# First layer norm's subtraction and scaling moved from VectorE to GpSimd, as two whole-tile operations

### Which function is being tuned?

```python
def _layernorm(x, w, b):
    mu = jnp.mean(x, axis=-1, keepdims=True)
    var = jnp.var(x, axis=-1, keepdims=True)
    return (x - mu) * jax.lax.rsqrt(var + EPS) * w + b
...
xn = _modulate(_layernorm(x, ln1_w, ln1_b), shift_a, scale_a)
q, k, v = xn @ wq + bq, xn @ wk + bk, xn @ wv + bv      # then split into heads
scores = jnp.einsum('bhqd,bhkd->bhqk', q, k) / math.sqrt(hd)
out = jnp.einsum('bhqk,bhkd->bhqd', jax.nn.softmax(scores, axis=-1), v)
x = x + (out @ wo + bo)
xn = _modulate(_layernorm(x, ln2_w, ln2_b), shift_f, scale_f)
x = x + (gelu(xn @ w1 + b1) @ w2 + b2)
```

### What was edited?

For batches 1 to 7 the subtraction of the mean and the multiplication by the inverse root are no longer four VectorE instructions of 128x256 with both operations in each. GpSimd does them over all four pieces at once, the subtraction and then the multiplication, 128x1024 each, between its split of q (n = 2) and of k (n = 3). Batch 0 and the second layer norm keep the VectorE form. A wait of GpSimd for the last normalisation, in the last batch, goes away.

```diff
@@ gpsimd
+            def normalise(b):
+
+                wait(pool, rstd_ok, b + 1)
+                wait(pool, x_turned, 2 * b)
+                wait(pool, x1_ok, 2 * b - 4)
+                pool.tensor_tensor(xhat[:, :, :], resid[:, one(b), :, :].rearrange("p b t d -> p (b t) d"),
+                                   mean_var[:, :, 0:1].to_broadcast([P, T, D]), ALU.subtract).then_inc(centred_ok, 1)
+                wait(pool, centred_ok, b)
+                pool.tensor_tensor(xhat[:, :, :], xhat[:, :, :], rstd[:, :, None].to_broadcast([P, T, D]),
+                                   ALU.mult).then_inc(xhat_ok, 1)
+
             def batch(i):
                 if live(i + 1, B):
                     inverse_root(i + 1, stats_ok, var_eps_ok, rstd_ok)
-                elif live(i, B):
-                    wait(pool, xhat_ok, B)
                 if live(i, B):
                     split_qk(i, 2)
+                if live(i + 1, B):
+                    normalise(i + 1)
+                if live(i, B):
                     split_qk(i, 3)
...
@@ vector
                                 mean_variance(i + 1, stats_ok)
-                            if g == 0 and t >= TILES - T:
-                                normalise(i + 1, (t - TILES + T,), rstd_ok, x_turned, xhat_ok)
                             if (g, t) == (1, 0):
                                 bias_columns(i + 1)
```

More of the change, by code:

```diff
@@ L160, in cond_transformer_block @@
         var_eps_ok, rstd_ok, resid_ok, v_ok = sem("var_eps_ok"), sem("rstd_ok"), sem("resid_ok"), sem("v_ok")
-        qk_lo_ok, qk_hi_ok = sem("qk_lo_ok"), sem("qk_hi_ok")
+        qk_lo_ok, qk_hi_ok, centred_ok = sem("qk_lo_ok"), sem("qk_hi_ok"), sem("centred_ok")
         bn2_ok, stats2_ok, xhat2_ok = sem("bn2_ok"), sem("stats2_ok"), sem("xhat2_ok")
```

### What did one profiled run look like?

One profiled execution on the slowest core, in us unless ns is written; L12 is line 12 of the kernel. 1 busy time (PEld: TensorE's weight loads), 2 busy tenths in 40 slices (PEclk: granted clock), 3 DMA queues, 4 the chain that ended last, 5 costly groups with the idle time before them and its releaser, 6 DMA issues.

```text
span 749.8 us, 14206 instructions
## 1 busy us (share of the span) xinstructions
PE 708.9 (95%) x4320; PEld 441.9 (59%) x4320; DVE 509.4 (68%) x965; ACT 447.0 (60%) x830; POOL 247.7 (33%) x220
## 2 busy tenths in 40 slices
PE   8899989999999999999999999999899999999997
PEld 7766434445454454444544444444358999999996
DVE  4266688888888878888888888778523555355510
ACT  2201677766766776776677777677774545445452
POOL 2741204204123221330421412130033666556653
PEclk9655799999999999999999999999999999999999
DMA  9412331122211221122211222121000000000001
GB/s 309 114 46 54 122 78 45 45 60 62 51 43 48 56 66 44 43 54 63 54 43 46 60 57 51 43 61 27 3 1 1 29 29 0 28 28 28 28 1 57
DMA packets 25144, 38.95 MB, mean 52 GB/s; under 512 B 6646, under 2 KB 10012, under 8 KB 25116
## 3 DMA queue, kind: packets, MB, share of 16 engines
q1 hardware_dynamic: 22876, 32.82, 17.0%
q10 hardware_dynamic: 2240, 5.77, 1.9%
HBM read 8.67 MB, written 4.19 MB: 17 GB/s over the span
## 4 chain that ended last, share of the span: by engine, by line
PE 78%; DVE 10%; issue 4%; ACT 4%; SPq 1%; POOL 1%; DMA 1%; DVEq 1%; ACTq 0%
PE pv L897 13%; PE shifted L924 13%; PE work L824 13%; PE scores L824 12%; PE scores L909 7%; PE shifted L1088 6%; DVE neg_max L728 5%; PE pv L1088 3%; PE scores L1088 3%; ACT probs L471 3%; PE turn L886 2%; DVE xhat L583 2%; PE work L864 1%; PE pv L966 1%; SPq L296 1%
## 5 line engine op out<-in xcount | busy, mean ns | idle before, releaser
L728 DVE TENSOR_REDUCE neg_max<-scores 128x1 f32<-128x512 f32 x512 | 330.1, 680 | 91.7 <-PE scores L909 90.4
L471 ACT ACTIVATE probs<-shifted 128x512 f32<-128x512 f32 x496 | 271.9, 598 | 95.5 <-PE shifted L924 91.9
L924 PE MATMUL shifted<-q_stack,k_stack 50*128 50x512 f32 x496 | 199.4, 465 | 16.7 <-ACT probs L471 15.7
L909 PE MATMUL scores<-k_stack,q_stack 48*128 48x512 f32 x512 | 197.3, 473 | 8.2 <-DVE neg_max L728 4.9
L924 PEld LDWEIGHTS shifted<-q_stack,k_stack 50*128 50x128 f32 x496 | 81.4, 186 | 153.6 <-ACT probs L471 135.0
L897 PE MATMUL pv<-probs,v_ones 128*32 128x512 f32 x1024 | 137.2, 608 | 1.5 <-ACT probs L471 1.5
L407 POOL TENSOR_TENSOR q_stack<-probs,q_stack 128x512 fp32r<-128x512 f32 x64 | 82.8, 1298 | 99.8 <-ACT probs L547 94.7
L544 ACT ACTIVATE q_stack<-scores,b_now 128x512 fp32r<-128x512 f32 x64 | 44.1, 690 | 87.0 <-PE scores L824 86.9
L909 PEld LDWEIGHTS scores<-k_stack,q_stack 48*128 48x128 f32 x512 | 80.5, 192 | 21.9 <-DVE neg_max L728 14.8
L583 DVE TENSOR_SCALAR xhat<-resid,mean_var,rstd 128x256 f32 (+1 forms) x64 | 64.7, 1045 | 24.3 <-POOL rstd L330 24.3
L328 POOL TENSOR_TENSOR rstd<-mean_var,eps 128x4 f32<-128x4 f32 x16 | 3.2, 201 | 165.9 <-DVE mean_var L574 165.9
(11 more groups left out here) (169 smaller groups left out, 1169.5 us busy)
## 6 DMA issues: line engine op xcount, KB each, us to landing
q_stack<-q_hi SPq DMA_DIRECT2D x128, 64.0 KB, 2.3
k_stack<-k_hi SPq DMA_DIRECT2D x128, 64.0 KB, 2.2
q_stack<-q_lo SPq DMA_DIRECT2D x64, 64.0 KB, 2.2
k_stack<-k_lo SPq DMA_DIRECT2D x64, 64.0 KB, 2.2
out_dram<-resid ACTq DMA_DIRECT2D x8, 512.0 KB, 2.6
probs<-in_L_cond_w_dram SPq DMA_DIRECT2D x2, 1024.0 KB, 10.4
resid<-in_x_dram SPq DMA_DIRECT2D x1, 2048.0 KB, 7.8
resid<-in_x_dram SPq DMA_DIRECT2D x1, 1536.0 KB, 16.5
```

What stands on the lines that cost most here:

```text
L471: act.activation(probs[:, kt % 2, h, :], ring[t % len(ring)][:, :], ACT.Exp, scale=float(HD) ** -0.5).then_inc(exp_ok, 1)
L728: dve.tensor_reduce(neg_max[:, g % 2, col:col + 1], scores[bank_of(TILES * g + t)][:, :], AX.X, ALU.max, negate=True).then_inc(max_ok, 1)
L909: pe.matmul(scores[bank_of(n)][:, :], q_stack[rows, g, pair, P * qt:P * qt + P], k_stack[rows, g, pair, :], start=True, stop=True).then_in ...
L924: pe.matmul(ring[t % len(ring)][:, :], k_stack[rows, slot, pair, P * kt:P * kt + P], q_stack[rows, slot, pair, :], start=True, stop=True). ...
```

### What were the times without the change?

| | |
|---|---|
| time, median of 3 runs | 753.75 us (750.86 to 755.26) |
| profiled execution, its own time | 751.6 us |
| span of its profile | 749.8 us |
| TensorE matmul busy | 708.9 us, 95% |
| VectorE busy | 509.4 us, 68% |
| ScalarE busy | 447.0 us, 60% |
| GpSimd busy | 247.7 us, 33% |
| chain of work that ended last | TensorE 78%, VectorE 10%, issue 4%, ScalarE 4% |
| VectorE line 583 (normalise, both layer norms), 64 times | 64.7 us busy |

### What did the forecast say?

The prediction took TensorE to set the attention's pace, except where VectorE falls behind with the maxima once a batch. Removing that stall, 7 x 1.15 = 8 us, gave a forecast of 746 us, between 741.5 and 751.5.

### What happened to the run time?

Change in run time: -0.78%.

| | before | after |
|---|---|---|
| time, median of 17 runs each | 752.38 us (750.86 to 755.26) | 746.70 us (743.72 to 756.51) |
| ratio | | 0.9922, 95% interval 0.9905 to 0.9939 |
| span of the profile (own time of that run) | 749.8 us (751.6) | 744.4 us (746.4) |
| from one batch's transpose at (1, 8) to the next, steady | 61.5 us | 60.3 us |

The kernel is 5.7 us faster, 0.8%. One of the 17 runs after, 756.51 us, was disturbed; the medians here count every run, the ratios leave such a run out.

What follows compares the result with a forecast made beforehand.

Steps and rivals of the forecast that it cites:

- The stall of 1.15 us a batch: From unit 0 into unit 1, TensorE waits about 1.15 us for VectorE's late maximum; the change removes this.
- That the rest of VectorE's time would give nothing: Removing about 4 us of VectorE work a batch gains nothing beyond the stall, since VectorE is otherwise ahead of TensorE.
- Seven batches: In the attention, the stall goes away in seven batches: 7 x 1.15 = 8 us gained.
- GpSimd's two operations: After splitting q, two 128x1024 operations at 2.43 us each, leaving some 7 us to spare before TensorE's transpose.
- The copy of the q and k biases as the way to a slower kernel: At (1, 0) VectorE's copy waits up to 2.43 us for GpSimd; reaching TensorE fully, 763 us; chance of slower 0.08.
- That the projection of v behind it hides the rest: Behind (1, 0), TensorE's projection of v was thought to hide most of the bias copy's wait of up to 2.43 us.

### Why was the prediction right, and where its sizes were off?

**The main cause.** Before, once a batch, the last of VectorE's four normalising instructions took 1.88 us in place of 0.40 us: it ended 0.15 us behind a bias addition of 2.43 us on GpSimd that was in progress when it began. The maximum behind it came late, and TensorE, which sets the pace, stood for 1.2 us. The change takes those instructions off VectorE, a steady batch goes from 61.5 to 60.3 us, and the kernel from 752.4 to 746.7 us. That the wait is the cause, and not the work, was shown by the kernel before with the bias addition alone moved later: VectorE kept all four instructions, the last took 0.40 us, the batch took 60.3 us, and the kernel 747.0 us against 752.1 us. The Trainium skill, page "SBUF — State Buffer", section "Who interferes with whom", says that VectorE's copies and tensor-scalar operations can, where their operands allow it, take the port pair that it shares with GpSimd, and then wait for a whole GpSimd instruction that began first, and that a reduction does not. The trace agrees: three of the four instructions waited and ended 0.15 us behind a GpSimd instruction, in the changed kernel the small copy of the q and k biases waited and ended 0.03 us behind one, while the 512 maxima all took 0.65 to 0.69 us.

**The stall of 1.15 us a batch.** The prediction read it from the distances between TensorE's groups of value products, 4.17 and then 5.12 us. Right: the longer one fell to 3.95 us, 1.17 us less.

**That the rest of VectorE's time would give nothing.** The four instructions took about 4 us a batch, and the prediction counted the stall alone. Right: in the kernel before with the bias addition moved later all four were still there, two of them still waited (0.89 and 0.85 us), and its batch was as short as with the change.

**Seven batches.** The prediction multiplied the stall by seven, 8 us. This factor was too large: six batches gain. In the first batch TensorE runs at a granted clock of 0.50 (stretch of 50 to 60 us of the profile before) and is itself what VectorE waits for; a piece of 2.62 us there delayed no batch. With the bias addition moved, the time between the first two transposes of normalised tiles stayed the same, 52.48 us before and 52.53 us then, both at a mean granted clock of 0.61. The later stretches gave 6 x 1.18 = 7.1 us: from the first transpose to the end of the span 738.0 us before, 731.0 us in that kernel.

**That the clock plays no part, by leaving it out.** In the profiled execution after, it fell to 0.50 in one steady batch for some 7 us, which cost 2.35 us (62.68 against 60.33 us). Of the 16 runs after in the ratio, the seven with a mean granted clock of 0.960 or more have a median of 745.37 us, 6.65 us below the eleven such runs of the kernel before that stood beside the experiments (752.02 us) and near what six batches give; the nine below 0.960 have a median of 748.86 us. So what is missing between 7.1 and 5.7 us goes with a lower clock; that the change brings the lower clock is not shown. The mean also covers the opening, the first 70 to 85 us, where the clock goes between its two levels (1.2 and 2.4 GHz) in every profile, and doesn't tell where it was low: the kernel before with the bias addition moved was profiled at 0.959 without a fall in a steady batch. The opening differs from run to run as well: between its first two transposes the profiled execution after took 50.04 us at a mean granted clock of 0.66, against 52.48 us at 0.61 before, and to the third 64.14 us at 0.84, against 62.62 us at 0.86 with the bias addition moved. Which condition brings the falls is open: the seven and a half microseconds before one were as busy as those a batch earlier without one.

**How near 746 us came to 746.7 us.** This is in part luck. The 8 us were taken from 753.75 us, the median of three runs, and 17 runs gave 752.38 us; the start was 1.4 us too high, and the gain, 5.7 us, was 2.3 us smaller than forecast.

**GpSimd's two operations.** Estimated at 2.43 us each from the bias addition, they took 1.89 us each; the tile was ready 7.5 us ahead of its transpose, near the 7 us of the forecast. The work cost nothing that shows: the kernel before with the bias addition moved later, with 15.43 us of GpSimd in a batch, was no faster than the changed one with 19.15 us.

**The copy of the q and k biases as the way to a slower kernel.** The prediction feared that this small VectorE copy would wait for a GpSimd operation, up to 2.43 us a batch. It did wait, but took 0.54 us in place of 0.15 us, since it met the first half of the split of k and not the bias addition. In the changed kernel with the normalising moved behind the bias addition, which took 746.9 us, the copy took 2.22 us, and 0.3 us a batch came through. That the projection of v behind it hides the rest, as the prediction has it, fits the rows, but no run tested it by itself.

### What carries over to other kernels?

Where a short VectorE instruction takes several times its shortest time in the trace, look whether it ends a fixed little behind a GpSimd instruction; if so, the remedy may be to move the GpSimd instruction, which here gave the same time as moving VectorE's work to GpSimd. Such a wait need not cost time: of three in a batch only one reached TensorE here. When an experiment shortens one engine's list, check what then starts earlier and what that meets. And where a gain is under 1%, compare batches at the same granted clock before reading the time of the whole kernel.

### What did the runs show that had not been expected?

- A VectorE copy of 16 bytes per partition, 0.15 us alone, took 2.22 us beside a GpSimd operation of 2.39 us.
- GpSimd's 128x1024 operations took 1.89 us where one operand is a single value per row and tile, spread over the columns, and 2.34 to 2.43 us in the bias addition, whose second operand is a row of 256 values repeated for each tile.
- TensorE's granted clock fell to 0.50 early in a unit 0 of the steady batches in three of the five kernels profiled, for about 7 us and 2.35 us of time each: once in the change and once with the normalising behind the bias addition, twice with it cut to 8 columns. The kernel before had none, nor had it with the bias addition moved, whose batch is the shortest (60.30 us). The mean over the whole kernel was below 0.960 in 9 of 16 runs of the change and in 2 of the 13 runs of the kernel before whose clock is on record. Why is not shown.
